# In the first attention layer, one chunk in four is summed from scaled rows split into high and low parts

**Profile.** One profiled execution on the slowest core, in us unless ns is written; L12 is line 12 of the kernel. 1 busy time (PEld: TensorE's weight loads), 2 busy tenths in 40 slices (PEclk: granted clock), 3 DMA queues, 4 the chain that ended last, 5 costly groups with the idle time before them and its releaser, 6 DMA issues. The chain is left out here.

```text
span 1530.7 us, 23094 instructions
## 1 busy us (share of the span) xinstructions
PE 1389.5 (91%) x7239; PEld 1105.5 (72%) x7239; DVE 1123.8 (73%) x2393; ACT 400.2 (26%) x1019; POOL 398.6 (26%) x391
## 2 busy tenths in 40 slices
PE   5899978898998789999799999969989999999991
PEld 4567634565555589999799999957989995555550
DVE  9988798899986299997787777772561346666667
ACT  2222202333333111111145554453222100000003
POOL 1000000000010000001477777400010027777740
PEclk9899979899999889999699999979999989999995
DMA  6354401223232586654788899632783459999963
GB/s 233 128 183 155 146 10 46 75 94 97 94 105 91 178 318 202 196 175 130 272 261 300 303 300 299 206 123 64 213 242 103 141 183 304 325 323 321 316 220 101
DMA packets 105814, 289.93 MB, mean 189 GB/s; under 512 B 17853, under 2 KB 47183, under 8 KB 105663
## 3 DMA queue, kind: packets, MB, share of 16 engines
q1 hardware_dynamic: 77551, 149.10, 30.7%
q0 software_dynamic: 28160, 139.52, 27.1%
HBM read 233.77 MB, written 57.14 MB: 190 GB/s over the span
## 5 line engine op out<-in xcount | busy, mean ns | idle before, releaser
L1346 DVE CUSTOM_DVE_ANT_0 fl_early<-masks,fl_gap 125x1250 bf16<-125x1250 f32 x100 | 140.1, 1463 | 22.5 <-DMA masks<-fl_d_k 19.2
L1430 DVE TENSOR_TENSOR masks<-masks,sl_ps 125x772 f32 x88 | 84.3, 958 | 80.8 <-PE sl_ps L1634 80.8
L817 PE MATMUL fr_ps<-fr_col_hot,fr_row_hot 125*128 x516 | 117.2, 358 | 29.0 <-DVE fr_col_hot L551 24.7
L863 PE MATMUL fr_ps<-fr_h,fr_shared 125*125 125x384 f32 x400 | 138.6, 494 | 0.7 <-DVE fr_raw L566 0.7
L1594 PE MATMUL sl_ps<-sl_wH,xH 128*125 128x386 f32 x360 | 125.6, 349 | 5.3 <-DVE sl_wL L1335 5.3
L1594 PE MATMUL fl_ps<-fl_wH,xH 128*125 128x384 f32 x360 | 123.3, 343 | 7.0 <-ACT fl_xs L1240 7.0
L1430 DVE TENSOR_TENSOR masks<-masks,fl_ps 125x776 f32 x88 | 84.7, 963 | 57.7 <-PE fl_ps L1630 57.7
L1214 POOL DMA_INDIRECT xH<-sl_d_xr,edge_row x88 | 90.3, 1026 | 127.9 <-DMA sl_d_xr<-sl_xs 99.5
L1594 PE MATMUL sl_ps<-sl_wL,xH 128*125 128x386 f32 x360 | 123.4, 343 | 0.0
L1594 PE MATMUL sl_ps<-sl_wH,xL 128*125 128x386 f32 x360 | 123.0, 342 | 0.0
L1594 PE MATMUL fl_ps<-fl_wH,xL 128*125 128x384 f32 x360 | 122.5, 340 | 0.0
(11 more groups left out here) (266 smaller groups left out, 2546.5 us busy)
## 6 DMA issues: line engine op xcount, KB each, us to landing
fr_raw<-in_w SPq DMA_DIRECT2D x36, 384.0 KB, 5.1
fl_d_xr<-fl_xs SPq DMA_DIRECT2D x60, 169.8 KB
sl_d_xr<-sl_xs SPq DMA_DIRECT2D x60, 168.9 KB
d_gap<-fr_gap SPq DMA_DIRECT2D x30, 312.5 KB, 2.6
fl_gap<-d_gap SPq DMA_DIRECT2D x30, 312.5 KB, 3.3
sl_before<-d_gap SPq DMA_DIRECT2D x30, 312.5 KB, 3.9
d_w1H<-xH SPq DMA_DIRECT2D x18, 384.0 KB, 2.3
d_w1L<-xH SPq DMA_DIRECT2D x18, 384.0 KB, 3.2
```

Source lines behind the costliest of these rows:

```text
L817: mm = pe.matmul(ps[:, par + h, 0:HC], row_hot[:, bass.ds(slot, 1), s, :].rearrange("p o n -> p (o n)"), col_hot[:, bass.ds(slot * TG + s, ...
L863: mm = pe.matmul(ps[0:P, 6 + hf, 0:FW], A[:, n % 2, j], h0[:, j, hf * FW:(hf + 1) * FW], start=(j == 0), stop=(j == NT - 1))
L1346: v.tensor_tensor_reduce(dump[:, i % 2], krow[h * R + r][0:P], gap_all[0:P, q % GR], 1.0, -3e38, ALU.subtract, ALU.max, mk[:, n, h, r:r + ...
L1430: v.tensor_tensor(a, a, ps[0:P, 2 * (p % PR):2 * (p % PR) + 2, 0:SW], ALU.add).then_inc(added, 1)
```

**Timings so far.**

| what | value |
|---|---|
| time, median of 3 runs (lowest to highest) | 1537.62 us (1532.96 to 1537.76) |
| profiled execution: time, span | 1532.67 us, 1530.7 us |
| TensorE busy (share of the span), instructions | 1389.5 us (91%), 7239 |
| VectorE busy | 1123.8 us (73%) |
| ScalarE busy | 400.2 us (26%) |
| GpSimd busy | 398.6 us (26%) |
| DMA | 289.93 MB, mean 189 GB/s |

**Task.**

```python
xr = jnp.einsum('nd,rdf->rnf', x, W)
oi, oj = xr[etype, dst], xr[etype, src]
alpha = jax.nn.leaky_relu(oi @ q + oj @ k, 0.2)
m = jax.ops.segment_max(alpha, dst, num_segments=n_nodes)
e = jnp.exp(alpha - m[dst])
z = jax.ops.segment_sum(e, dst, num_segments=n_nodes)
a = e / (z[dst] + EPS)
msg = (a[:, :, None] * oj.reshape(-1, heads, out_ch)).reshape(-1, heads * out_ch)
out = jax.ops.segment_sum(msg, dst, num_segments=n_nodes) + b
```

**Modification.** In the first layer, the last chunk of each group no longer gets weighted one-hots. Instead ScalarE multiplies its rows by the exponentials, head by head, and rounds them (`scH`); VectorE multiplies again and subtracts the rounded ones (`scL`); and TensorE multiplies both by the chunk's plain one-hots in rounded fp32, two halves of 388 columns each. The weighted one-hots are made for three chunks. The two new tiles lie in `wH` and `wL`, which are free by then. The diff, cut to its core; in the second layer `SPLIT` is false.

```diff
@@ relation_layer: tiles
-        plain = sb("plain", [CH, 2, 4, P], F32) if first else None
+        plain_r = sb("plain", [CH, 2, 4, P], F32R) if first else None
+        plain = plain_r[:].bitcast(F32) if first else None
+        S0 = RD * PW // 2 if first else 0
+        scH, scL = (m[:].rearrange("p b c f -> p (b c f)")[:, o:o + 4 * SW].rearrange("p (a d) -> p a d", a=2)
+                    for m, o in ((wH, S0), (wL, 2 * PW if first else 0)))
...
+        SPLIT = first
+        NW = 3 if SPLIT else 4
...
@@ ScalarE
+            def scaled_high(q):
+                act.wait_ge(exped, q + 1)
...
+                if q >= 2:
+                    act.wait_ge(pair_done, 2 * (q - 1))
+                r = rows(q)[:, 3]
+                for s in range(NSEG if first else 1):
+                    o, n = (s * (W + 2), W + 2) if first else (0, 2 * SW)
+                    ins = act.activation(scH[:, q % 2, o:o + n], r[:, o:o + n], ACT.Copy, scale=ex[:, 4 * q + 3, s:s + 1])
+                ins.then_inc(row_high, 1)
...
-                    for c in range(4):
+                    for c in range(NW):
                         for h in range(HD, H):
                             ins = act.activation(hot[:, q % 2, c, h], plain[:, q % 2, c], ACT.Copy, scale=ex[:, 4 * q + c, h:h + 1])
                     ins.then_inc(hot_made_act, 1)
+                if SPLIT:
+                    scaled_high(q)
@@ VectorE
                     v.wait_ge(hot_made_act, q - 1)
-                v.tensor_tensor(plain[:, q % 2], io_1[:].rearrange("p (o n) -> p o n", o=1).to_broadcast([CH, 4, P]),
+                    if SPLIT:
+                        v.wait_ge(pair_done, 2 * (q - 1))
+                v.tensor_tensor(plain_r[:, q % 2], io_1[:].rearrange("p (o n) -> p o n", o=1).to_broadcast([CH, 4, P]),
...
-                    v.tensor_tensor(hot[:, q % 2, :, 0:HD],
-                                    plain[:, q % 2].rearrange("p c (o n) -> p c o n", o=1).to_broadcast([CH, 4, HD, P]),
-                                    ex[:, 4 * q:4 * q + 4, 0:HD].rearrange("p c (h o) -> p c h o", o=1).to_broadcast([CH, 4, HD, P]),
+                    v.tensor_tensor(hot[:, q % 2, 0:NW, 0:HD],
+                                    plain[:, q % 2, 0:NW].rearrange("p c (o n) -> p c o n", o=1).to_broadcast([CH, NW, HD, P]),
+                                    ex[:, 4 * q:4 * q + NW, 0:HD].rearrange("p c (h o) -> p c h o", o=1).to_broadcast([CH, NW, HD, P]),
...
+            def scaled_low(q):
+                v.wait_ge(row_high, q + 1)
+                r = rows(q)[:, 3]
+                for s in range(NSEG if first else 1):
+                    o, n = (s * (W + 2), W + 2) if first else (0, 2 * SW)
+                    ins = v.scalar_tensor_tensor(out=scL[:, q % 2, o:o + n], in0=r[:, o:o + n], scalar=ex[:, 4 * q + 3, s:s + 1],
+                                                 in1=scH[:, q % 2, o:o + n].bitcast(F32), op0=ALU.mult, op1=ALU.subtract)
+                ins.then_inc(row_low, 1)
@@ VectorE, the loop over groups
                 if q >= 2:
                     add_pair(p + 1, ts[(p + 1) % 8])
+                if SPLIT and 1 <= q <= NQ:
+                    scaled_low(q - 1)
                 if q < NQ:
...
@@ TensorE, pair(p)
                 for c in (2 * p, 2 * p + 1):
+                    if SPLIT and c % 4 == 3:
+                        pe.wait_ge(row_low, q + 1)
+                        one = plain_r[:, q % 2, 3] if first else one_r[:, q % 2]
+                        for a in range(2):
+                            for part in (scH, scL):
+                                mm = pe.matmul(ps[0:P, 2 * (p % PR) + a, 0:SW], one, part[:, q % 2, a * SW:(a + 1) * SW],
+                                               start=False, stop=(part is scL), skip_group_check=first)
+                        continue
                     r = rows(q)[:, c % 4]
```

More of the change, by code:

```diff
@@ L1001, in relation_layer @@
         ex = sb("ex", [CH, NCH, H], F32)
-        plain = sb("plain", [CH, 2, 4, P], F32) if first else None
+        plain_r = sb("plain", [CH, 2, 4, P], F32R) if first else None
[3 more added lines that the diff above has]
+                    for m, o in ((wH, S0), (wL, 2 * PW if first else 0)))
+        one_r = None if first else wH[:].rearrange("p b c f -> p (b c f)")[:, 4 * SW:4 * SW + 2 * P].rearrange("p (a n) -> p a n", a=2)
         zr = sb("zr", [P, NT, H], F32)
@@ L1046, in relation_layer @@
             S("alpha_made"), S("exped"), S("plain_made"), S("hot_made"), S("hot_made_act"), S("pair_done"), S("added"))
+        row_high, row_low = S("row_high"), S("row_low")
         zr_made, taken, brow_first_in, zr_first_made = S("zr_made"), S("taken"), S("brow_first_in"), S("zr_first_made")
@@ L1269, in h_high @@
                                ps[:, b:b + 2, 0:3 * P].rearrange("p a (c n) -> p a c n", n=P), ACT.Copy).then_inc(hh_made, 1)
+            def scaled_high(q):
+                act.wait_ge(exped, q + 1)
+                if q == 0:
+                    act.wait_ge(xr_done, NU)
+                if q >= 2:
[5 more added lines that the diff above has]
+                ins.then_inc(row_high, 1)
             act.activation(kwH[:], wqk[:].rearrange("p c a h r -> p c (a h r)"), ACT.Copy).then_inc(kw_high, 1)
@@ L1417, in weighted_hot @@
                 else:
-                    for c in range(4):
+                    if SPLIT:
+                        if q == 0:
+                            v.wait_ge(xr_done, NU)
+                        v.tensor_scalar(one_r[:, q % 2], io_1[:], slot_dst[:, 4 * q + 3:4 * q + 4], None, ALU.is_equal)
+                    for c in range(NW):
                         ins = v.tensor_scalar(hot[:, q % 2, c, 0], io_1[:], slot_dst[:, 4 * q + c:4 * q + c + 1],
```

**Forecast.** TensorE was taken as the bound before; with the change, a ring of VectorE and ScalarE sets 6.0 instead of 5.2 to 5.27 us a group. 44 x 0.76 = 33 us more gives 1571 us, range 1556 to 1589.

**Effect.** Slower: a run takes 1.7% more time than it did.

With the change the kernel takes 1563.38 us (median of 9 runs, 1557.11 to 1568.33) against 1537.48 us before (10 runs, 1531.50 to 1541.19). The ratio is 1.0172, 95% interval 1.0151 to 1.0193: slower by 26 us or 1.7%, and the interval lies above 1.

A forecast was written before the change was run, and what follows sets the result against it.

The forecast's parts named there:

- The ring and its length: First layer's sum: VectorE's low parts, plain one-hots, ScalarE's one-hots and high parts form a loop of about 6.0 us a group.
- 44 x 0.76 = 33 us: First layer's 44 groups: each takes 6.0 instead of 5.2 to 5.27 us, adding 33 us in all.
- TensorE is the bound: First layer's sum over edges: TensorE is busy for all of 40 us, about 5.2 us for a group of 32 records.
- the prediction's way to a faster kernel: High and low pieces take 1.4 us for both, ring 4.6, group TensorE's 4.7: about 1514 us; chance of faster 0.04.
- 0.6 us saved on TensorE: Each group's last chunk on TensorE falls from 1.31 to about 0.72 us, at most 26 us in all.
- VectorE's own sum of some 5.2 us: VectorE's own work in a first-layer group also takes some 5.2 us, so the saving on TensorE can't show.

**Why the time rose, and where the prediction held.**

The change made the kernel 26 us slower (1537.5 to 1563.4 us) because it closed a ring of two engines. In each group of four chunks VectorE makes the low parts (what rounding takes off the scaled rows of one chunk) ahead of the next group's plain one-hots and alpha; from these ScalarE makes the exponential, its one-hots and the high parts (the rounded rows); and from those VectorE makes the next low parts. One turn takes 5.96 us, a group of the sum took 5.27 before, and there are 44 groups. Three measurements show that it is this ring and not the amount of work. With the low parts moved behind alpha, the same operations took 1548.0 us. With three of four high parts left out on ScalarE, VectorE and TensorE as they were, it took 1540.6 us. With VectorE's additions halved, outside of the ring, it took 1559.6 us, the group stayed at 5.95 us, and VectorE's wait for the high parts grew from 0.85 to 1.62 us.

The first of these did not get the whole 26 us back since the gathers of rows on GpSimd were the next limit: with one gather in four left out as well, the kernel with the low parts behind alpha took 1526.0 us.

The prediction (1571 us, 1556 to 1589) point by point:

- **The ring and its length.** It was forecast at about 6.0 us from four terms: low parts 1.40, plain one-hots to ScalarE's first one-hot 1.35, six one-hots 1.82, high parts 1.36, and handovers. The trace has 1.33, 1.36, 1.75 and 1.52, the last with the handover. This step held.
- **44 x 0.76 = 33 us.** Mis-sized: 26 us by the medians, 27.4 by the profiled spans. The rise was taken from 5.24 us, about the middle of "5.2 to 5.27", to 6.0; the group before was 5.27, and 5.96 - 5.27 = 0.69 us makes 30 us. The first eight groups, longer than the rest already before, also rose less, from 48.5 to 53.1 us together (0.57 each).
- **"TensorE is the bound."** Only half of it. TensorE was busy all the time, but GpSimd's gathers also ran back to back: 122 in 160 us, 5.25 us for a group's four, and they waited for TensorE 0.9 us in all. With TensorE's part of the change alone, no high or low parts made, the kernel took 1532.1 us, just 4 us less than before (ratio 0.9972, 0.9958 to 0.9986); with one gather in four left out as well it took 1514.8 us. So the prediction's way to a faster kernel, 1514 us if high and low parts cost half, could not have come true even with free splitting: four gathers a group held that at 1532. No step of the prediction had the gathers in it.
- **0.6 us saved on TensorE.** It is 0.34: the group is 4.93 us where TensorE alone sets it, not 4.67. Both rates were read rightly: 24 plain records at 5.27 / 32 = 0.165 us and four rounded ones of 388 columns at 0.175 us make 4.65 us. The other 0.28 us a group is lost where TensorE changes from plain to rounded products and back, which the sum put at nothing. The Trainium skill, "FP8 and Floating Point Precision", section "TensorE Precision Notes", says that true fp32 takes four passes through the array. The trace agrees: 8 records of 0.165 us, 1.32 us a plain chunk, against two rounded passes at 4 x 0.175 = 0.70 us, 3.8 to 1 a pass. About half of the columns' time is therefore all that a high and low split can save.
- **VectorE's own sum of some 5.2 us, "so the saving on TensorE can't show".** About right in size, and the next limit in line rather than the acting one: with the ring opened and a gather left out, VectorE was busy 155.9 of 160 us at 5.08 us a group. That is below the 5.27 of before, so some of the saving does show there (1526.0 us, ratio 0.9944).

Left open: what sets the time from one gather to the next. It is not one number: 1.31 us before the change, with the DMA engines 90% busy at 301 GB/s, but 1.40 us with the low parts behind alpha, with them 86% busy at 281 GB/s, so full DMA engines alone don't explain it. The runs that left gathers out cut the work of GpSimd and of the DMA engines alike.

**What to carry to other kernels.**

Before work is moved from a full engine to idle ones, draw the loop from one round to the next through both engines and add up its steps: two engines at 84% and 60% can set a longer round than a third at 100% did. Where the new operation stands in its engine's order can matter more than what it costs; placed behind the operation that feeds the other engine, it is out of the loop. And see whether a second unit is also back to back in the bottleneck's stretch, because then a faster bottleneck buys only the difference between the two.

**What the runs showed of the hardware that was not expected.**

- A change from plain fp32 to rounded fp32 products on TensorE and back cost 0.28 us for each group of four rounded products (4.93 us, where the records at their own rates make 4.65). From start to start it is 0.32 us behind the first rounded product and 0.37 us behind the last, 0.17 to 0.18 within. What the engine does then is not shown.
- This loss hardly shows in the matmuls' busy time, which was 158.9 of 160 us with TensorE setting the pace; the weight loads were busy for 149.1. The Trainium skill, "Perfetto Trace Analysis", section "Identifying the Most-Contended Engine", says that matmul busy time is a poor measure of headroom and weight-load busy time a better one. The trace agrees: 160 - 149.1 = 10.9 us in 32.5 groups is 0.34 us a group, the 0.33 us for which the weight loads stand idle behind the four rounded products, and near the 0.28 us that is lost.
- Gathers that waited for nothing in the trace did not all take the same time: before the change most followed each other after 1.25 us and every fourth after 1.51; with the low parts behind alpha up to 2.06 us passed. What lengthens them is not shown.
